# The end of a two-layer kernel: sums, gates and results of the last tiles in another order

### Which function is being tuned?

```python
xn = _layernorm(x)
s = _L1_attn_ref(xn, ...)          # a recurrence, then a layer norm with ln_w, ln_b
# _L1_ffn_ref(xn, ...):
routed = ...                       # each token through the one expert its router picked
shared = _silu_mul(x @ shared_gate_up) @ shared_down
ffn = routed + shared              # (1024, 256)
g = _silu(ffn)
x = x + s * g                      # the output
```

### What was edited?

VectorE adds the routed rows of tiles 0 to 3 ahead of the last round's inner rows instead of after the loop, and ScalarE does their two gates ahead of its last copy of transposes. Tile 5's product is no longer copied out of PSUM and added to later: `last_rows` adds the routed rows straight out of PSUM, as for tiles 6 and 7. Tile 6's product (round M - 2) goes to PSUM bank 7, which is free by then. The results are made tile by tile in between, in the order (0, 1), (2, 3), 4, 5, 6, 7.

```diff
-        LAST = ((0, 2), (2, 2), (6, 1), (4, 1), (5, 1), (7, 1))
+        LAST = ((0, 2), (2, 2), (4, 1), (5, 1), (6, 1), (7, 1))
+        down_bank = lambda m: B7 if m == M - 2 else BD
...
             for m in range(M):
                 early_piece(m)
+                if m == M - 1:
+                    with_routed(0, 2)
+                    with_routed(2, 2)
                 inner_rows(m)
...
-                for n in downs_in(m):
-                    out_rows(n)
+                if m < M - 1:
+                    for n in downs_in(m):
+                        out_rows(n)
                 piece(m)
...
-            def last_rows(t):
-                dve.wait_ge(sem("s_down"), M - NT + t + 1)
-                dve.wait_ge(sem(f"s_gathered{t // 2}"), 16)
-                tt(y[:, t, :], ps[:, BD, 0:D], routed[:, t, :], ALU.add).then_inc(sem("s_acc"), 1)
+            def last_rows(t):
+                m = M - NT + t
+                dve.wait_ge(sem("s_down"), m + 1)
+                dve.wait_ge(sem(f"s_gathered{t // 2}"), 16)
+                tt(y[:, t, :], ps[:, down_bank(m), 0:D], routed[:, t, :], ALU.add).then_inc(sem("s_acc"), 1)
...
-            with_routed(0, 2)
-            with_routed(2, 2)
+            with_routed(4, 1)
+            result(0)
+            last_rows(5)
+            result(1)
             last_rows(6)
-            result(0)
-            with_routed(4, 1)
-            dve.wait_ge(sem("s_acc"), M - 2)
-            with_routed(5, 1)
+            result(2)
+            result(3)
             last_rows(7)
-            for n in range(1, 6):
-                result(n)
+            result(4)
+            result(5)
...
-            inner_turned(M - 1)
-            joined = 0
-            for t, w in LAST:
-                if t < 6:
-                    joined += 1
-                    act.wait_ge(sem("s_ffn"), joined)
+            def gate(n):
+                t, w = LAST[n]
+                if n < 3:
+                    act.wait_ge(sem("s_ffn"), n + 1)
                 else:
                     act.wait_ge(sem("s_acc"), M - NT + t + 1)
                 A(y[:, t:t + w, :], y[:, t:t + w, :], ACT.Silu).then_inc(sem("s_g1"), 1)
+
+            gate(0)
+            gate(1)
+            inner_turned(M - 1)
+            for n in range(2, 6):
+                gate(n)
...
             def down(m):
                 pe.wait_ge(sem("s_hT_sb"), m + 1)
-                if m >= 1:
+                if m == M - 2:
+                    bank7(None, None)
+                elif m == M - 1:
+                    pe.wait_ge(sem("s_acc"), M - 2)
+                elif m >= 1:
                     pe.wait_ge(sem("s_acc"), m)
...
-                    last = mm_(ps[:, BD, 0:D], innT_sb[m % 2][:, k * P:(k + 1) * P], weight(m, DK * 2 * FF + k * D, D),
+                    last = mm_(ps[:, down_bank(m), 0:D], innT_sb[m % 2][:, k * P:(k + 1) * P], weight(m, DK * 2 * FF + k * D, D),
                                start=(k == 0), stop=(k == 3))
```

More of the change, by code:

```diff
@@ L829, in early_piece, with with_routed @@
                     variance(k, x2)
+            def with_routed(t, tiles):
+                v = slice(t, t + tiles)
+                dve.wait_ge(sem(f"s_gathered{t // 2}"), 16)
+                tell(tt(y[:, v, :], y[:, v, :], routed[:, v, :], ALU.add), "s_ffn")
             for m in range(M):
                 early_piece(m)
+                if m == M - 1:
+                    with_routed(0, 2)
+                    with_routed(2, 2)
                 inner_rows(m)
@@ L837, in _ @@
                     row_numbers(k)
-                for n in downs_in(m):
-                    out_rows(n)
+                if m < M - 1:
+                    for n in downs_in(m):
+                        out_rows(n)
                 piece(m)
-            def with_routed(t, tiles):
-                v = slice(t, t + tiles)
+            def last_rows(t):
+                m = M - NT + t
+                dve.wait_ge(sem("s_down"), m + 1)
                 dve.wait_ge(sem(f"s_gathered{t // 2}"), 16)
-                tell(tt(y[:, v, :], y[:, v, :], routed[:, v, :], ALU.add), "s_ffn")
-            def last_rows(t):
-                dve.wait_ge(sem("s_down"), M - NT + t + 1)
-                dve.wait_ge(sem(f"s_gathered{t // 2}"), 16)
-                tt(y[:, t, :], ps[:, BD, 0:D], routed[:, t, :], ALU.add).then_inc(sem("s_acc"), 1)
+                tt(y[:, t, :], ps[:, down_bank(m), 0:D], routed[:, t, :], ALU.add).then_inc(sem("s_acc"), 1)
             def result(n):
```

### What did one profiled run look like?

The page is one execution under the profiler, slowest core; times in us unless marked ns, Lnnn a source line. Parts: engine busy times, 40 slices in busy tenths (PEclk is TensorE's granted clock), DMA queues, the critical chain, the costliest instruction groups (busy, mean ns, idle before and its releaser), DMA issues.

```text
span 465.8 us, 8154 instructions
## 1 busy us (share of the span) xinstructions
PE 439.5 (94%) x2408; PEld 297.5 (64%) x2408; DVE 312.6 (67%) x1051; ACT 265.5 (57%) x677; POOL 196.5 (42%) x275
## 2 busy tenths in 40 slices
PE   3999997999999999999999999999799999999992
PEld 2765555666766766777777778655465566666652
DVE  6199667677677678888898867675444356225666
ACT  2644526667667767778778754279932176453122
POOL 2067437768787767651111001148401582132210
PEclk9999998999999999999999999999899999999998
DMA  8991270658657110010000006899200111100032
GB/s 279 212 280 26 47 214 0 92 89 96 94 82 98 46 35 13 2 46 2 2 2 0 3 1 243 274 390 391 68 23 13 38 44 45 52 28 24 23 113 91
DMA packets 35786, 42.17 MB, mean 91 GB/s; under 512 B 10176, under 2 KB 29760, under 8 KB 35232
## 3 DMA queue, kind: packets, MB, share of 16 engines
q1 hardware_dynamic: 34496, 38.58, 32.2%
q0 software_dynamic: 1104, 3.02, 1.7%
q10 hardware_dynamic: 144, 0.07, 0.1%
HBM read 27.22 MB, written 6.04 MB: 71 GB/s over the span
## 4 chain that ended last, share of the span: by engine, by line
PE 74%; DVE 9%; DMA 4%; ACT 4%; issue 3%; POOL 3%; SPq 2%; DVEq 0%; ACTq 0%
PE ps L1614 14%; PE ps L1628 9%; PE ps L236 7%; PE ps L1506 6%; PE ps L229 6%; PE ps L1273 5%; PE ps L228 5%; PE ps L1396 4%; PE ps L1345 4%; PE ps L1309 3%; DMA R<-R 2%; SPq L394 2%; PE ps L1286 2%; PE ps L1443 2%; POOL sorted_rows L977 2%
## 5 line engine op out<-in xcount | busy, mean ns | idle before, releaser
L280 ACT ACTIVATE MB<-MB,mx 128x128 f32<-128x128 f32 (+1 forms) x128 | 57.1, 447 | 48.3 <-DVE mx L247 48.0
L270 POOL TENSOR_SCALAR MB<-MB,ri 128x128 f32<-128x128 f32 (+1 forms) x128 | 68.8, 550 | 35.8 <-DVE ri L262 35.3
L280 ACT ACTIVATE R<-R,mx 128x128 f32<-128x128 f32 (+1 forms) x128 | 50.6, 447 | 12.2 <-DVE mx L247 11.9
L247 DVE CUSTOM_DVE_ANT_0 MB<-ps,tables 128x128 f32<-128x128 f32 (+1 forms) x128 | 40.3, 352 | 25.0 <-PE ps L229 24.7
L1614 PE MATMUL ps<-EXP,rope_feat 128*128 x120 | 54.1, 593 | 0.0
L731 DVE TENSOR_TENSOR MB<-MB,ps 128x512 f32<-128x512 f32 x23 | 15.8, 686 | 51.2 <-ACT MB L1250 28.4
L1250 ACT ACTIVATE MB<-ps 128x512 f32<-128x512 f32 x23 | 13.7, 597 | 61.0 <-PE ps L1614 60.9
L247 DVE CUSTOM_DVE_ANT_0 R<-ps,tables 128x128 f32<-128x128 f32 (+1 forms) x128 | 40.3, 353 | 7.8 <-PE ps L229 7.5
L256 DVE COPY EXP<-ps 128x384 f32<-128x384 f32 x80 | 43.7, 547 | 1.8 <-PE ps L236 1.8
L1345 PE MATMUL ps<-EXP,y 128*128 128x512 f32 x64 | 34.2, 616 | 4.5 <-ACT xnT L1072 3.1
L1614 PEld LDWEIGHTS ps<-EXP,rope_feat 128*128 128x128 f32 x120 | 22.5, 190 | 23.8 <-issue 23.4
(11 more groups left out here) (256 smaller groups left out, 1021.7 us busy)
## 6 DMA issues: line engine op xcount, KB each, us to landing
EXP<-in_w_gu SPq DMA_DIRECT2D x8, 1024.0 KB, 13.1
R<-R SPq DMA_DIRECT2D x64, 64.0 KB, 2.0
EXP<-in_w_dn SPq DMA_DIRECT2D x8, 512.0 KB, 12.4
EXP<-in_w_nope SPq DMA_DIRECT2D x1, 2048.0 KB, 10.7
EXP<-in_w_o SPq DMA_DIRECT2D x1, 2048.0 KB, 13.5
EXP<-xn SPq DMA_DIRECT2D x16, 128.0 KB, 4.6
EXP<-EXP SPq DMA_DIRECT2D x16, 128.0 KB, 4.8
MB<-sorted_rows SPq DMA_DIRECT2D x15, 128.5 KB, 2.0
```

The costliest lines, as they stand in the source:

```text
L247: last = nc.vector.tensor_tensor_reduce(out=c.scr[l % c.scr_depth][:, lo:hi], in0=ps[:, c.banks[u % c.depth], lo:hi], in1=mask[:, lo:hi], ...
L270: last = nc.gpsimd.tensor_scalar(v[:, lo:hi], v[:, lo:hi], ri[:, at, k + q:k + q + 1], 1.0, ALU.mult, ALU.mult)
L280: last = nc.scalar.activation(c.prob[l % c.prob_depth][:, lo:hi], c.scr[l % c.scr_depth][:, lo:hi], ACT.Exp, bias=c.least(l, q), scale=-1. ...
```

### What were the times without the change?

| | us |
|---|---|
| median of 3 runs (lowest to highest) | 466.31 (465.36 to 467.04) |
| the profiled execution | 468.38 |
| its span in the profile | 465.8 |
| TensorE matmul busy over the span | 439.5 (94%) |
| VectorE busy over the span | 312.6 (67%) |
| ScalarE busy over the span | 265.5 (57%) |

### What was expected?

VectorE was taken to set the end: from 452.34, 1.76 + 2.64 + 3.17 = 7.6 us of work to about 460.0, then a 2.5 us store. The end moves 3.2 to 3.3 us ahead, 466.31 - 3.2 = 463.1; predicted 463.2, range 462.0 to 465.2.

### Did it help?

The kernel now needs 0.68% less time.

The changed kernel takes 463.38 us (median of 4 runs, 463.01 to 463.58) against 466.44 us for the kernel before (the three runs of the page before and a fourth, 466.56): a ratio of 0.9932 with a 95% interval of 0.9909 to 0.9955, so 2.1 to 4.2 us less. Measured a second time on another occasion, it took 462.27 us against 466.91 (ratio 0.9915, 0.9886 to 0.9945).

A forecast was written before the change was run, and what follows sets the result against it.

The forecast's parts named there:

- And again for products that queue behind one bank: Kernel's last 15 us, before the change: VectorE also waited for products queued behind one bank, a copy or addition between each two.
- The last inner rows still start on time: Ahead of the last inner rows: two double additions, 0.7 us each, end near 451.6; inner rows still start near 451.65.
- ScalarE's two early gates fit: ScalarE near the end: two early gates, 0.7 us each, fit ahead of 453.56, where its last copy starts.
- 7.6 us of VectorE work without a hole: VectorE from 452.34: four additions of 0.44, two wide pairs, four narrow ones, 7.6 us, ending at about 460.0.
- TensorE is done over a microsecond ahead of need: Last two products: TensorE, free of the bank, runs them from 453.5, 1.74 us each, done at 457.0.
- The rival, a second gather that lands late and holds up the last inner rows,: Last inner rows: second gather one to four microseconds late, VectorE and TensorE wait, ending near 468; slower given 0.03.

### Why was the prediction right?

The kernel was predicted to go from 466.31 to 463.2 us, in a range of 462.0 to 465.2, and it took 463.38.

**The main cause.** VectorE's own work sets the end of this kernel once its inputs come in time, and before the change it stood idle three times ahead of it: 1.53 us ahead of the last inner rows, 0.79 us ahead of the copy of tile 5's product, 0.88 us ahead of tile 6's addition, together 3.20 us. After the change it is idle for none of it. The copy is gone, and tile 5's sum comes out of PSUM: from start to start, copy and sum took 0.34 + 0.45 us and the one addition takes 0.33, 0.46 us less. 3.20 + 0.46 = 3.66 us; measured, from the last round's SiLU to VectorE's last operation, are 12.34 - 8.66 = 3.68 us, and the same 8.66 in a second trace of the changed kernel. That the account meets the measurement to 0.02 us is in part luck: the two double sums took up 1.54 us in the first hole where they had taken 1.41 us behind it, and two smaller terms go the other way (VectorE's work behind the inner rows starts 0.09 us before their recorded end, and tile 7's addition, 0.07 us late for TensorE before, is on time).

**"And again for products that queue behind one bank."** This was the reading of VectorE's two later holes, and it was too broad. With the second bank alone in the kernel before, the hole ahead of tile 6's addition shrank from 0.88 to 0.47 us, and the hole of 0.79 us ahead of tile 5's product was the same. The shared bank made 0.41 us of the 1.67 us of these two holes; the rest was VectorE standing in front of a product that was not ready while it had other work. With the results' order alone the 0.88 us closed without a second bank, and the stretch gained 0.90 us.

**"The last inner rows still start on time."** This step put the two double sums into the hole, ending just as the inner rows could start, and the second gather's rows landing in time. The sums ended at 450.47, the inner rows started at 450.55, 0.69 us after the SiLU's start, exactly as before (451.65 against 450.96). With the sums put behind the inner rows the stretch was 1.45 us longer.

**"ScalarE's two early gates fit."** They took 1.15 us for the two and left 0.48 us idle ahead of the copy that TensorE needs.

**"7.6 us of VectorE work without a hole."** This step took all of VectorE's work behind the last inner rows as one dense run. It was right in kind and 0.3 us too large. From the end of the inner rows (451.24) to the end it took 7.28 us. The mis-sized term is the addition: it was priced at 0.44 us each, and the three out of PSUM cost 0.33 us from start to start (452.94 to 453.27), as VectorE's next operation does not wait for them. The end was then rounded from 459.9 to 460.0, and the gain given as 3.2 to 3.3 us; the terms themselves give 463.30 - 459.91 = 3.39, and 3.68 were measured.

**"TensorE is done over a microsecond ahead of need."** This was said of the last product, against VectorE's addition out of PSUM. It was done 0.64 us ahead (455.88 against 456.52). TensorE kept its time: counted from the SiLU, its end came 6.02 us later, and 457.0 - 450.96 = 6.04 had been forecast. VectorE came sooner than priced. TensorE's freedom still mattered: with tile 6's product back in the shared bank, and all else changed, TensorE waited 1.08 and 0.61 us, VectorE 0.82 and 0.56, and 1.58 of the 3.68 us were lost. But in the kernel before, the other bank alone gave 0.45 us in the stretch and nothing that could be measured in the whole time (466.40 against 466.29 us). The Trainium skill, in "Perfetto Trace Analysis", section Matmuls, asks for independent products to rotate through PSUM banks so that the reads of one overlap the next products. The traces agree on the overlap (both products ran in 3.62 us without a gap), and here it paid when the reading engine was on time: 1.58 us of the stretch against 0.45.

**The rival, a second gather that lands late and holds up the last inner rows,** did not come about: its rows were there by 449.78, 3.97 us after the first gather was issued.

**The parts don't add up.** Alone in the kernel before, the bank gave 0.45 us of the stretch, the order of results 0.90, the early sums 0.04: 1.39 us for three parts, of 3.68 together. (The fused addition of tile 5 and the early gates were not run alone.) The early sums show why: moved alone, they filled 1.53 us of hole, and the next hole grew from 0.88 to 2.15 us. Taken out of the whole change, they cost their full 1.45 us.

**Where luck came in** is the whole time. It was forecast at 463.2 us, 3.1 under 466.31, and came at 463.38, 3.06 under 466.44, while the stretch that the change acts on gained 3.68. A second comparison gave 462.27 against 466.91 us, a gain of 4.64. The intervals of the two gains (2.1 to 4.2 and 2.6 to 5.3 us) hold 3.68, and nothing made them narrower. A part of the scatter is TensorE's clock: one dip between 320 and 360 us costs 1.6 to 1.8 us (38.28 against 36.72 us and 38.29 against 36.54 between two fixed operations around it, in kernels that came to the first of them at the same time), half of the effect, and of eight traces six had it. The mean granted clock was 0.992 over 43 executions of the kernel before and 0.995 over 28 of the changed one or of it less one part. Whether that difference goes with the change or with the occasion is open.

### What carries over to other kernels?

At the end of a kernel, add up the idle time of the engine that finishes last, from the point where its inputs begin to arrive. That sum, plus the work a fusion removes, sized what the reordering gave here: 3.66 us by the account, made afterwards, and 3.68 measured. A move into one hole pays only if the work behind it can close up; where the next operation still waits for another engine, the hole moves and nothing is gained, so free the waits (a second bank) and refill the order together. Where executions differ by more than the effect, compare a stretch that begins at an event the change can't move.

### What did the runs show of the hardware?

In these traces an operation of VectorE that the next one waits for took more time, from start to start, than one that it did not. In the trace after, results of one tile start 0.45 us after each other's first half, which they wait for (454.93 to 455.38), and 0.34 us after an operation of the same size and type that they don't wait for (455.38 to 455.72), though each is recorded as 0.42 us busy. For two tiles it is 0.72 and 0.61 us (453.27 to 453.99 to 454.60). It is the same for additions alone: a sum with routed rows, which VectorE waits for before it goes on, took 0.45 us (451.15 to 451.60), and the addition of a residual, which it does not wait for, 0.34 (455.38 to 455.72). So the wait costs 0.11 us at both sizes. All of these operations signal a semaphore; what differs is whether VectorE waits for it. The Trainium skill, in "VectorE: DVE Perf Modes", section The DRAIN you can't avoid, tells of eight copies that took the same time with a semaphore after each as with one after the last only; for these additions and products in float32, with the wait or without it, the measurement differs, and it decides here.

TensorE's granted clock dips in some executions and not in others, far from the change. From 330 to 340 us it was 0.83, between its two levels, in the traces of before and of after, and 1.00 in that of the changed kernel with its two double sums put behind the inner rows. The changed kernel and the one with its double sums late ran alike until then: the same indirect DMA starts at 323.84 us in both, and TensorE was busy for 8.02 and 8.03 of the 10 us from 320 on. From there to the next indirect DMA it took 38.28 us with the dip and 36.72 without. The trace of the kernel before has a second dip, 0.83 from 70 to 80 us, that no other of the eight has.
